# Two elementwise products exchanged between VectorE and GpSimd, and work moved across the edges of four stages

## The chip, the cores and the metric

One core of one Trainium2 chip runs the whole program in one launch. Its engines are TensorE (PE, with the weight loads shown apart as PEld), VectorE (DVE), ScalarE (ACT) and GpSimd (POOL); SyncE (SP) issues most DMAs. The metric is the device time of one execution in microseconds, lower is better.

## The reference

2048 tokens (8 x 256) of 512 numbers pass through four residual blocks, each on a layer norm of the rows:

```
x = x + wkv(layernorm(x), ctx)                      # a scan over 256 steps
x = x + moe16(layernorm(x))                         # latent experts, all 16 computed for each token
    acc += w[:, e] * ((xl @ rw1[e].T) * relu(xl @ rwg[e].T)**2 @ rw2[e].T);  out = shared + acc @ Wup.T
x = x + retention(layernorm(x), ctx)
    Q, K, V = x, ctx, ctx each @ Wh, per head;  A = max(|sum over batch of (Q K^T) * mask|, 1)
    O = A V;  Y = group norm of O's rows;  out = (relu(x @ wg) * Y) @ wo
x = x + ffn(layernorm(x))                           # shared experts + the 2 best of 16 routed ones
```

## The kernel before, in words

Tokens lie in 16 tiles of 128 (NT), taken as 4 groups (NG) of 4 tiles (GT), 512 tokens wide. The program is six stages, one function each, and all engines meet between them: a mix stage (0 to 230 us of the profile), the expert stage (`latent_moe_stage`, 231 to 505.5), `query_stage` (to 597.8), `attention_stage` (to 681), `output_stage` (to 750) and `route_stage` (to the end). Within a stage each engine has its own stream of instructions, written out by hand, and semaphores join them: an engine waits for a count that another one raises, and whatever stands behind in that engine's stream waits too. Products are made in three passes of split numbers: a value is copied to a rounded high part (`_hi`), the rest is subtracted to a low part (`_lo`), and `product` (L57) adds hi x hi, hi x lo and lo x hi in PSUM. So nearly every operand of PE has a ScalarE copy and a subtraction behind it.

*Expert stage* (L725). 16 experts of 8 steps each (4 groups, 2 halves of the hidden size); `n` counts the 128 steps. In a step PE makes a gate and an up product (`gate`, `up`, 2 PSUM banks each) and, four steps later (`DOWN_LAG`), adds the down product to `acc`. ScalarE takes relu and square of the gate (L823, L828); VectorE multiplies by `up` to `prod` (L865); GpSimd multiplies that by the token's weight for the expert to `hid` (L798); two steps later (`SPLIT_LAG`) ScalarE makes `hidp_hi` (L816) and VectorE `hidp_lo` (L856). In the sixth step of each expert VectorE also splits the next expert's weights (L852), and GpSimd's product of that step waits for it in so many words:

```
elif m % HALVES == DOWN_LAG + 1:
    pool.wait_ge(w_lo, e + i + 2)
```

SP loads an expert's weights and its row of token weights (`gates`) one pair of experts ahead.

*Query stage* (L1065). For each group: PE's `sums`, VectorE's norm of the rows, PE's turns (transposes through 2 banks, read by ScalarE and subtracted by VectorE, L1147), then 8 fills, PE products for 4 heads' queries and 4 chunks of the output gate (`outputs`). PE runs a group's sums, 6 fills of the group before, the group's turns and the last 2 fills of the group before.

*Attention stage* (L1201). For each of 4 heads: keys from the split context, value turns (L1401), score products, next head's keys, and the output product `o`, on PE in this order. VectorE does `values` (L1343), the next context, then `attention` (mask, absolute value, maximum, split), then the next keys and queries. GpSimd copies a head's weights from all heads' (`place_weights`). ScalarE copies `o` to its place in `queries` in 4 parts for each head (L1296).

*Output stage* (L1442). A group norm over each row: VectorE's statistics (L1004), GpSimd's power (L1001) that gives `rstd`, VectorE's rows `yn` (L1015). `w_out` is loaded at the stage's start by SP (L954), its high part made by ScalarE (L962) and its low part by GpSimd (L968). `Norm.on_pool` makes one group's factors.

*Route stage* (L1623). PE turns the normed rows (`x_turns`), makes logits (`logits_part`), turns them (`turn_logits`), and fills the time of VectorE's plan (which tokens go to which of 47 slots) with shared-expert products (`up_part`, `down_part`). Then the slots run to 1009 us, PE-paced, and the rest of the shared products ends the program. The rows of groups 0 to 2 are normed on ScalarE (L1057), those of group 3 on VectorE (L1061).

Of the kernel before, what the change touches and what calls it, by code (L numbers as in the profile page):

```python
# [40 lines left out]
LN_EPS = 1e-5  # L41
# [67 lines left out]
def is_last(g):  # L109

    return isinstance(g, int) and g == NG - 1
# [613 lines left out]
def latent_moe_stage(nc, kept, io):  # L725
# [9 lines left out]
    with ExitStack() as ctx:  # L735
# [44 lines left out]
        @block.gpsimd  # L780
        def _(pool):
            pool.memset(zeros[:, :], 0.0).then_inc(zeros_set, 1)
            clear(pool, kept.finished)

            def pair_of_experts(e, last=False):
                for m in range(2 * HALVES):
                    n = e * HALVES + m
                    i, g = m // HALVES, m % HALVES // HJ
                    if m % HALVES == 0:
                        pool.wait_ge(gates_loaded[i], e * 8 + 16)  # L790

                    if m % HALVES == DOWN_LAG + 1 and last and m > HALVES:
                        pool.wait_ge(query_w.lo_ready, 2)
# [8 lines left out]
            with pool.Fori(1, E0 // 2 - 1) as pair:  # L802
                e = 2 * pair
                pair_of_experts(e)
            pair_of_experts(E0 - 2, last=True)
# [43 lines left out]
        def _(dve):  # L849
# [4 lines left out]
            def lo(n, m):  # L854
                dve.wait_ge(hid_hi, n + 1)
                dve.tensor_tensor(hidp[1][:, m % 4], hid[:, m % 4], whole(hidp[0][:, m % 4]),  # L856
                                  ALU.subtract).then_inc(hid_lo, 1)

            def pair_of_experts(e, last=False):
                for m in range(2 * HALVES):  # L860
                    n = e * HALVES + m
                    dve.wait_ge(relu2_ready, n + 1)
                    dve.wait_ge(up_filled, n + 1)
                    wait_count(dve, hid_ready, n - 1)
                    dve.tensor_tensor(prod[:, m % 2], up_bank[m % 2][:, :], relu2[:, m % 2],  # L865
                                      ALU.mult).then_inc(prod_ready, 1)
                    if m >= SPLIT_LAG or not starts(e):
                        lo(n - SPLIT_LAG, m - SPLIT_LAG)
# [11 lines left out]
            for m in range(2 * HALVES - SPLIT_LAG, 2 * HALVES):  # L880
                lo((E0 - 2) * HALVES + m, m)
# [95 lines left out]
class Norm:  # L977
# [18 lines left out]
    def on_pool(self, pool, n):  # L996
# [9 lines left out]
    def meanvar_on_vector(self, dve, n, meanwhile=None):  # L1006
        for i in range(GT):
            wait_alone(dve, self.stats_ready, n * GT + i + 1, self.passed)
            dve.bn_aggr(self.meanvar[:, i, :], self.stats[:, i, :]).then_inc(self.meanvar_ready, 1)
        if meanwhile is not None:  # L1010
            meanwhile()
# [53 lines left out]
def query_stage(nc, kept, io):  # L1065
# [3 lines left out]
    with ExitStack() as ctx:  # L1069
# [12 lines left out]
        filled, read = sem("filled2"), sem("read2")  # L1082
        block = ctx.enter_context(nc.Block())
# [5 lines left out]
        def _(pool):  # L1089
            norm.pool_start(pool)  # L1090
            split.on_pool(pool, range(len(split.parts)))
            norm.on_pool(pool, 0)
            norm.on_pool(pool, 1)
            clear(pool, kept.finished)
            with pool.Fori(2, NG) as g:
                norm.on_pool(pool, g)
# [9 lines left out]
        def _(act):  # L1106
# [19 lines left out]
            outputs(NG - 1, range(FILLS))  # L1126

        @block.vector
        def _(dve):
# [21 lines left out]
            with dve.Fori(1, NG) as g:  # L1151
                rows(g)

        @block.tensor
        def _(pe):
# [31 lines left out]
            def both(g):  # L1187

                sums(g)
                outputs(g - 1, range(0, 6))  # L1190
                turns(g)
                outputs(g - 1, range(6, FILLS))
# [8 lines left out]
def attention_stage(nc, kept, io):  # L1201
# [6 lines left out]
    with ExitStack() as ctx:  # L1208
# [3 lines left out]
        w_head = mem.pair("head_w", [P, P])  # L1212
# [18 lines left out]
        ones_set, o_filled, o_read = sem("att_ones_set"), sem("o_filled"), sem("o_read")  # L1231
        block = ctx.enter_context(nc.Block())
# [1154 lines left out]
```

## Time and profile before

| | |
|---|---|
| median of 3 runs | 1067.31 us (1066.31 to 1068.91) |
| profiled execution | 1067.41 us, its span 1065.4 us |
| mean granted clock of PE | 0.962 of 2.4 GHz |
| busy: PE, PEld | 917.2 us (86%), 724.7 us (68%) |
| busy: VectorE, ScalarE, GpSimd | 719.5 us (68%), 478.1 us (45%), 377.8 us (35%) |

Busy time is that of instructions at work, not of waits. In windows, the clock is given as a share of full speed, and 0.50 is the lower of PE's two levels. In brackets behind a row of the timeline stands how long the engine was idle before it and whose work ended that idle time; `x4` stands for four like instructions drawn together, with their duration together.

### The profile page before, as it was taken

Reading aid. Unit: us, or ns where it says so; the run is one execution under the profiler, and the core shown is the slowest. Engines: PE = TensorE matmul, PEld = TensorE weight load, DVE = VectorE, ACT = ScalarE, POOL = GpSimd, SP = SyncE. Lnnn points to the kernel's source line nnn. Section 1 sums busy time; section 2 is a strip of 40 time slices with the busy share of each in tenths; the row PEclk is TensorE's granted clock in tenths of the full one; section 3 lists DMA queues with packets and bytes.
Section 4 is the critical chain, followed back from the end, with each engine's and each line's share of the span. In section 5 each row is a group of like instructions: output and inputs, shape, how many; then the busy total and the mean of one; then the engine's idle time right before and its main releaser. Section 6 shows DMA issues by size and latency. Waiting matters only on the chain. (4 is left out here: it accounts for less than half of the span.)

```text
span 1065.4 us, 14971 instructions
## 1 busy us (share of the span) xinstructions
PE 917.2 (86%) x4445; PEld 724.7 (68%) x4447; DVE 719.5 (68%) x1243; ACT 478.1 (45%) x842; POOL 377.8 (35%) x329
## 2 busy tenths in 40 slices
PE   1148677799999999998789798699889999999998
PEld 1137565678878778786577577577667777777686
DVE  5968989847677776777643477589767454545467
ACT  3425353348888888887233446245521111101121
POOL 4521020017877878776200000212401222222074
PEclk9998888899999999999799999889899999999999
DMA  6210200031322212120200120301312667764377
GB/s 214 93 40 1 70 1 0 1 135 64 109 76 86 108 54 108 65 97 0 70 1 1 39 80 1 118 3 40 119 67 103 208 225 251 246 215 135 109 234 240
DMA packets 36728, 101.90 MB, mean 96 GB/s; under 512 B 5121, under 2 KB 5633, under 8 KB 34113
## 3 DMA queue, kind: packets, MB, share of 16 engines
q1 hardware_dynamic: 22304, 66.49, 17.7%
q0 software_dynamic: 6320, 20.71, 6.5%
q10 hardware_dynamic: 8064, 14.21, 3.7%
q8 instruction: 20, 0.33, 0.1%
q14 instruction: 20, 0.16, 0.0%
HBM read 80.56 MB, written 20.84 MB: 95 GB/s over the span
## 5 line engine op out<-in xcount | busy, mean ns | idle before, releaser
L798 POOL TENSOR_TENSOR expert_hid<-expert_prod,expert_gates 128x512 f32<-128x512 f32 x128 | 206.4, 1618 | 64.1 <-DVE expert_w_lo L852 32.5
L865 DVE TENSOR_TENSOR expert_prod<-up,expert_relu 128x512 f32<-128x512 f32 x128 | 88.4, 691 | 80.2 <-ACT expert_relu L828 72.1
L1779 POOL DMA_INDIRECT route_rows<-xn_scratch,slot_token x47 | 44.7, 952 | 185.7 <-PE turn L2168 135.8
L856 DVE TENSOR_TENSOR expert_hidp_lo<-expert_hid,expert_hidp_hi 128x512 fp32r<-128x512 f32 x128 | 101.7, 795 | 0.1
L1831 ACT ACTIVATE route_rows<-up 128x256 f32<-128x256 f32 x47 | 18.1, 385 | 169.2 <-PE up L2181 169.2
L823 ACT ACTIVATE expert_relu<-gate 128x512 f32<-128x512 f32 x128 | 76.2, 595 | 32.1 <-PE gate L61 30.7
L816 ACT ACTIVATE expert_hidp_hi<-expert_hid 128x512 fp32r<-128x512 f32 x128 | 80.4, 628 | 20.8 <-POOL expert_hid L798 18.1
L2191 PE MATMUL row<-w_ring,route_rows 128*128 x188 | 88.3, 593 | 0.0
L828 ACT ACTIVATE expert_relu<-expert_relu 128x512 f32<-128x512 f32 x128 | 79.5, 621 | 0.1
L2017 DVE COPY route_rows<-row 128x512 f32<-128x512 f32 x47 | 32.5, 692 | 41.7 <-PE row L2191 41.7
L59 PE MATMUL out<-xnt_hi,w_front_hi 128*128 128x512 f32 x96 | 41.6, 433 | 18.4 <-issue 16.9
L274 POOL TENSOR_SCALAR vareps<-meanvar 128x4 f32<-128x4 f32 x8 | 6.5, 808 | 135.6 <-DVE meanvar L438 135.6
L59 PE MATMUL gate<-latent_p_hi,expert_w_hi 128*128 128x512 f32 x128 | 51.9, 406 | 1.5 <-DVE expert_prod L865 0.6
L910 PE MATMUL acc<-expert_hidp_hi,expert_w_hi 128*128 128x512 f32 x128 | 50.5, 395 | 3.0 <-DVE expert_hidp_lo L856 3.0
L910 PE MATMUL acc<-expert_hidp_hi,expert_w_lo 128*128 128x512 f32 x128 | 50.3, 393 | 0.0
L910 PE MATMUL acc<-expert_hidp_lo,expert_w_hi 128*128 128x512 f32 x128 | 50.1, 391 | 0.0
L60 PE MATMUL gate<-latent_p_lo,expert_w_hi 128*128 128x512 f32 x128 | 49.9, 390 | 0.0
L61 PE MATMUL gate<-latent_p_hi,expert_w_lo 128*128 128x512 f32 x128 | 49.9, 390 | 0.0
L59 PE MATMUL up<-latent_p_hi,expert_w_hi 128*128 128x512 f32 x128 | 49.9, 390 | 0.0
L61 PE MATMUL up<-latent_p_hi,expert_w_lo 128*128 128x512 f32 x128 | 49.9, 389 | 0.0
L60 PE MATMUL up<-latent_p_lo,expert_w_hi 128*128 128x512 f32 x128 | 49.8, 389 | 0.0
L333 ACT ACTIVATE xn<-x_rows,minus_mean_rstd,rstd 128x512 f32<-128x512 f32 x32 | 23.5, 804 | 55.1 <-POOL minus_mean_rstd L282 55.1
(374 smaller groups left out, 2451.3 us busy)
## 6 DMA issues: line engine op xcount, KB each, us to landing
expert_gates<-gate_scratch SPq DMA_DIRECT2D x16, 1024.0 KB, 5.4
y_scratch<-route_rows ACTq DMA_DIRECT2D x47, 256.0 KB
w_ring<-in_wrt_up SPq DMA_DIRECT2D x16, 512.0 KB, 3.9
w_ring<-in_wrt_down SPq DMA_DIRECT2D x16, 512.0 KB, 5.5
expert_raw<-in_experts SPq DMA_DIRECT2D x16, 384.0 KB, 3.0
x_rows<-in_x SPq DMA_DIRECT2D x4, 1024.0 KB, 5.2
ctx_t<-in_ctx_t SPq DMA_DIRECT2D x4, 1024.0 KB, 5.4
ctx_raw<-in_ctx_t SPq DMA_DIRECT2D x4, 1024.0 KB, 4.7
```

Of the source, the lines that this page charges most:

```text
L59: pe.matmul(out, w[0], x[0], start=first, stop=False)
L60: pe.matmul(out, w[0], x[1], start=False, stop=False)
L61: return pe.matmul(out, w[1], x[0], start=False, stop=last)
L798: pool.tensor_tensor(hid[:, m % 4], prod[:, m % 2], gates[:, i, g * GW:(g + 1) * GW], ALU.mult).then_inc(hid_ready, 1)
L816: act.activation(hidp[0][:, m % 4], hid[:, m % 4], ACT.Copy).then_inc(hid_hi, 1)
L823: act.activation(relu[:, m % 2], gate_bank[m % 2][:, :], ACT.Relu).then_inc(relu_done, 1)
L828: act.activation(relu2[:, m % 2], relu[:, m % 2], ACT.Square).then_inc(relu2_ready, 1)
L856: dve.tensor_tensor(hidp[1][:, m % 4], hid[:, m % 4], whole(hidp[0][:, m % 4]), ALU.subtract).then_inc(hid_lo, 1)
L865: dve.tensor_tensor(prod[:, m % 2], up_bank[m % 2][:, :], relu2[:, m % 2], ALU.mult).then_inc(prod_ready, 1)
L910: done = pe.matmul(acc[g][:, :], w[a][:, :], h[b], start=False, stop=False, skip_group_check=True)
L1779: pool.indirect_dma_start(rows[:, s % 2, :], None, kept.xn_dram, bass.IndirectOffsetOnAxis(slot_token[:, s:s + 1], 0)).then_inc(fetched[s ...
L2191: done = pe.matmul(row_bank[i][:, :], mid_t[i][:, j], w_ring[:, bass.ds(place, 1), CU + j * D:CU + (j + 1) * D] .rearrange("p o m -> p (o ...
```

## The change

In the expert stage `hid` and `hidp_lo` change engines: VectorE makes `hid` right behind `prod`, GpSimd makes the subtraction two steps later, and no engine but PE waits for `w_lo` any more. In the query stage seven fills stand ahead of the turns and one behind them; GpSimd places the first head's weights and ScalarE and VectorE split the first context between the last fills. In the attention stage SP loads the second head's context at the start, not behind the first one's split; the first head's score products and VectorE's `attention` go ahead of its value turns and `values`; the last head's four outputs come in another order, so that group 0 is complete after the second; VectorE then takes group 0's statistics and GpSimd its factors. In the output stage GpSimd waits for group 0's rows before it splits `w_out`. In the route stage ScalarE norms group 3's rows, `logits_part(3)` precedes `turn_logits(2)`, two row additions stand inside `place()`, and `up_part(1, (1,))` ahead of `sum_ids()`.

```diff
 # expert stage, GpSimd
-                    elif m % HALVES == DOWN_LAG + 1:
-                        pool.wait_ge(w_lo, e + i + 2)
-                    pool.wait_ge(prod_ready, n + 1)
-                    wait_count(pool, hid_lo, n - 3)
-                    pool.tensor_tensor(hid[:, m % 4], prod[:, m % 2], gates[:, i, g * GW:(g + 1) * GW],
-                                       ALU.mult).then_inc(hid_ready, 1)
+            def low(n, m):
+                pool.wait_ge(hid_hi, n + 1)
+                pool.tensor_tensor(hidp[1][:, m % 4], hid[:, m % 4], whole(hidp[0][:, m % 4]),
+                                   ALU.subtract).then_inc(hid_lo, 1)
...
 # expert stage, VectorE, behind prod
-                        lo(n - SPLIT_LAG, m - SPLIT_LAG)
+                    if m % HALVES == 0:
+                        dve.wait_ge(gates_loaded[i], e * 8 + 16)
+                    dve.wait_ge(prod_ready, n + 1)
+                    wait_count(dve, hid_lo, n - 3)
+                    dve.tensor_tensor(hid[:, m % 4], prod[:, m % 2], gates[:, i, g * GW:(g + 1) * GW],
+                                      ALU.mult).then_inc(hid_ready, 1)
...
 # query stage: GpSimd; ScalarE (VectorE subtracts to latp[1]); PE
+            for n in range(2):
+                pool.tensor_copy(kept.w_first[n][:, :], whole(kept.w_head[n][:, 0:P])).then_inc(first_placed, 1)
+                act.activation(latp[0][:, part], kept.ctx_raw[:, part], ACT.Copy).then_inc(ctx_hi, 1)
+                outputs(NG - 1, range(2 * g, 2 * g + 2))
-                outputs(g - 1, range(0, 6))
+                outputs(g - 1, range(FILLS - 1))
                 turns(g)
-                outputs(g - 1, range(6, FILLS))
+                outputs(g - 1, range(FILLS - 1, FILLS))
...
 # attention stage: GpSimd's end; VectorE's end; both engines' outputs
+            norm.pool_start(pool)
+            norm.factors_on_pool(pool, 0)
+            dve.wait_ge(o_read, (KD - 1) * 4 + 2)
+            for i in range(GT):
+                norm.stats_on_vector(dve, 0, i, kept.queries[:, :, i * P:(i + 1) * P])
+            norm.means_on_vector(dve, 0)
-                    s, half = n // 2, n % 2
+                    s, half = (n % 2, n // 2) if is_last_head(h) else (n // 2, n % 2)
 # attention stage, PE
             def head(h, more):
+                if not starts(h):
+                    turn_values(h)
                 pe.wait_ge(key_lo, h * NG + NG)
...
+                if starts(h):
+                    turn_values(h)
                 if more:
                     make_keys(h + 1)
 # output stage, GpSimd
-            norm.pool_start(pool)
-            norm.on_pool(pool, 0)
+            pool.wait_ge(norm.normed, GT)
             split.on_pool(pool, range(len(split.parts)))
 # route stage: ScalarE; VectorE; PE
             high_x(2)
+            normed_x(3)
-            normed_x(3)
+            low_x(2)
             members(0, best(0))
-            low_x(2)
+            low_x(3)
...
             logits_part(2)
+            logits_part(3)
             turn_logits(2)
-            logits_part(3)
             turn_logits(3)
...
-            up_part(1, (0,))
+            up_part(1, (0, 1))
             sum_ids()
```

## Rows read from the trace of the kernel before

**Rows 1.** windows: stretch us, busy PE PEld DVE ACT POOL, clock, DMA share, GB/s
```profile
231.00:505.60 274.60, 268.54 (x1155) 214.86 (x1152) 194.91 (x277) 226.52 (x405) 206.43 (x128) 0.99 0.23 87
...
750.20:820.60 70.40, 62.84 (x319) 50.08 (x320) 51.09 (x136) 24.80 (x41) 10.79 (x21) 0.95 0.21 77
...
820.60:1065.40 244.80, 239.06 (x1357) 180.59 (x1355) 131.00 (x196) 31.05 (x67) 76.40 (x77) 1.00 0.64 208
```

**Rows 2.** waits of the expert stage: waiting, releaser: us, times, longest
```profile
POOL expert_hid L798 <- DVE expert_w_lo L852: 32.5, 15, 2.2
```

**Rows 3.** timeline, expert stage: start, us, engine, line, operation, tiles, [idle before]
```profile
341.14 0.68 DVE L856 TENSOR_TENSOR expert_hidp_lo<-expert_hid,expert_hidp_hi 128x512 fp32r<-128x512 f32 x1
...
341.30 1.67 POOL L798 TENSOR_TENSOR expert_hid<-expert_prod,expert_gates 128x512 f32<-128x512 f32 x1 [0.36 <-DVE expert_prod L865]
...
344.00 0.95 DVE L852 TENSOR_TENSOR expert_w_lo<-expert_raw,expert_w_hi 128x768 fp32r<-128x768 f32 x1
...
345.46 1.54 DVE L856 TENSOR_TENSOR expert_hidp_lo<-expert_hid,expert_hidp_hi 128x512 fp32r<-128x512 f32 x1
...
348.42 0.19 PEld L59 LDWEIGHTS gate<-latent_p_hi,expert_w_hi 128*128 128x128 f32 x1 [0.50 <-DVE expert_prod L865]
...
350.60 0.39 PE L59 MATMUL gate<-latent_p_hi,expert_w_hi 128*128 128x512 f32 x1
...
352.64 0.39 PE L59 MATMUL gate<-latent_p_hi,expert_w_hi 128*128 128x512 f32 x1
...
365.12 0.19 PEld L59 LDWEIGHTS gate<-latent_p_hi,expert_w_hi 128*128 128x128 f32 x1 [0.50 <-DVE expert_prod L865]
```

**Rows 4.** one line's instructions, lines 798 and 865: ns shortest/median/longest
```profile
L798 POOL TENSOR_TENSOR expert_hid<-expert_prod,expert_gates x128: 1279/1675/1756, 234.3 to 499.2; 128x512 f32<-128x512 f32 x128
...
L865 DVE TENSOR_TENSOR expert_prod<-up,expert_relu x128: 682/692/693, 233.5 to 498.5; 128x512 f32<-128x512 f32 x128
```

**Rows 5.** timeline of PE in the query stage
```profile
534.82 0.41 PE L1168 MATMUL turn<-ident,xn 128*128 128x128 f32 x2 [1.32 <-DVE xn2t_lo L1147]
```

**Rows 6.** windows view of attention's first head
```profile
608.00:614.70 6.70, 6.01 (x29) 6.04 (x29) 5.12 (x12) 3.27 (x6) 0.00 (x0) 0.50 0.01 2
```

**Rows 7.** timeline of PE in attention's first head
```profile
608.69 1.94 PE L1401 MATMUL value<-ident,keys 128*128 128x128 f32 x8 [3.44 <-DVE valuep_lo L1343]
...
610.28 0.56 PE L59 MATMUL score<-queryp_hi,keyp_hi 128*128 128x256 f32 x1
...
617.84 0.44 PE L59 MATMUL key<-latent_p_hi,head_w_hi 128*128 128x512 f32 x1
...
621.00 0.40 PE L59 MATMUL o<-valuep_hi,attp_hi 128*128 128x512 f32 x1
```

**Rows 8.** timeline, end of attention and start of the output stage
```profile
677.41 0.60 ACT L1296 ACTIVATE queries<-o 128x512 f32<-128x512 f32 x1 [0.72 <-PE o L61]
...
681.04 2.47 DVE L1004 BATCH_NORM_STATS2 out_norm_stats<-queries 128x6 f32<-128x512 f32 x4 [6.77 <-PEq L1208]
...
684.27 1.04 POOL L1001 TENSOR_TENSOR out_norm_rstd<-out_norm_vareps,out_norm_minus_half 128x4 f32<-128x4 f32 x1
...
687.83 3.96 POOL L968 TENSOR_TENSOR w_out_lo<-route_rows,w_out_hi 128x512 fp32r<-128x512 f32 x3 [0.83 <-ACT w_out_hi L962]
...
693.58 1.92 DVE L1015 TENSOR_SCALAR yn<-queries,out_norm_meanvar,out_norm_rstd 128x512 f32<-128x512 f32 x4 [1.24 <-POOL out_norm_rstd L1001]
```

**Rows 9.** timeline of PE in the router
```profile
766.89 1.23 PE L2106 MATMUL turn<-ident,route_rows 128*128 128x128 f32 x8 [3.11 <-DVE xn3t_late_lo L1882]
...
779.43 0.50 PE L59 MATMUL up<-xn3t_early_hi,w_shup_hi 128*128 128x512 f32 x1 [0.32 <-DVE logits L1910]
...
798.29 0.50 PE L59 MATMUL row<-w_shdown_hi,hid5p_hi 128*128 128x512 f32 x1 [1.50 <-DVE x_rows L1894]
...
807.90 1.56 PE L2160 MATMUL plan<-route_rows,shared_w_raw 128*128 128x94 bf16 x32 [1.00 <-DVE route_rows L1982]
```

**Rows 10.** groups by line, ScalarE's rows of the router
```profile
L1057 ACT ACTIVATE route_rows<-x_rows,route_offset,route_rstd 128x512 f32<-128x512 f32 x12 | 8.8, 804 | 4.9 <-POOL route_offset L1054 4.9
```

More of the change, by code:

```diff
@@ L783, in _, with pair_of_experts @@
             clear(pool, kept.finished)
-            def pair_of_experts(e, last=False):
-                for m in range(2 * HALVES):
[L787 to L793, printed above, removed]
-                    elif m % HALVES == DOWN_LAG + 1:
-                        pool.wait_ge(w_lo, e + i + 2)
-                    pool.wait_ge(prod_ready, n + 1)
-                    wait_count(pool, hid_lo, n - 3)
-                    pool.tensor_tensor(hid[:, m % 4], prod[:, m % 2], gates[:, i, g * GW:(g + 1) * GW],
-                                       ALU.mult).then_inc(hid_ready, 1)
+            def low(n, m):
+                pool.wait_ge(hid_hi, n + 1)
+                pool.tensor_tensor(hidp[1][:, m % 4], hid[:, m % 4], whole(hidp[0][:, m % 4]),
+                                   ALU.subtract).then_inc(hid_lo, 1)
+            def pair_of_experts(e):
+                for m in range(2 * HALVES):
+                    if m >= SPLIT_LAG or not starts(e):
+                        low(e * HALVES + m - SPLIT_LAG, m - SPLIT_LAG)
             pair_of_experts(0)
-            with pool.Fori(1, E0 // 2 - 1) as pair:
+            with pool.Fori(1, E0 // 2) as pair:
                 e = 2 * pair
                 pair_of_experts(e)
-            pair_of_experts(E0 - 2, last=True)
+            for m in range(2 * HALVES - SPLIT_LAG, 2 * HALVES):
+                low((E0 - 2) * HALVES + m, m)
         @block.scalar
@@ L1152, in _ @@
                 rows(g)
+            for g in range(NG):
+                part = slice(g * GW, (g + 1) * GW)
+                dve.wait_ge(ctx_hi, g + 1)
+                dve.tensor_tensor(latp[1][:, part], kept.ctx_raw[:, part], whole(latp[0][:, part]),
+                                  ALU.subtract).then_inc(ctx_lo, 1)
         @block.tensor
@@ L1211, in attention_stage @@
         mask, ctx_raw, w_all, ctxp = kept.mask, kept.ctx_raw, kept.w_head, kept.latp
-        w_head = mem.pair("head_w", [P, P])
+        w_head = kept.w_first
         keys = sb("keys", [P, T])
@@ L1260, in ctx_parts @@
             def ctx_parts(h):
-                if starts(h):
-                    act.wait_ge(kept.ctx_loaded, 16)
-                else:
-                    act.wait_ge(ctx_loaded, h * 16)
+                act.wait_ge(ctx_loaded, h * 16)
                 wait_count(act, key_filled, h * NG)
@@ L1364, in head @@
             def head(h, more):
+                if starts(h):
+                    attention(h)
                 values(h)
@@ L1402, in head @@
                     done.then_inc(value_turned, 1)
+            def head(h, more):
+                if not starts(h):
+                    turn_values(h)
                 pe.wait_ge(key_lo, h * NG + NG)
@@ L1871, in _ @@
         def _(dve):
-            def normed_x(g):
-                dve.wait_ge(router.rstd_ready, g + 1)
-                for i in range(GT):
-                    dve.wait_ge(turned, (g - 2) * GT + i + 1)
-                    dve.wait_ge(row_stored[g % 2][i], 16)
-                    router.row_on_vector(dve, kept.x, g * GT + i, xn[g % 2][:, i, :])
             def low_x(g):
```

81 lines of the change are left out of this document (41 added, 40 removed).

## The prediction

> **What bounds the kernel now.** I read the busy table and the windows by stage first, then the waits and the timeline of each stage that the change touches. The profiled execution took 1067.41 us (span 1065.4, 2.0 around it), 0.1 above the median of the runs, 1067.31, so the sum below is made against 1067.4. TensorE (PE) bounds nearly everything: it is busy 268.54 of 274.60 us in the expert stage, 62.84 of 70.40 in the router before the slots, 239.06 of 244.80 from there to the end [rows 1]. So a cut in another engine's time counts only where PE waits for it: at most 6.06 us in the expert stage and 7.56 in the router. From 820.6 on PE's clock is 1.00 and DMA share 0.64, so what is won before the slots is kept to the end one to one.
>
> **Expert stage (gate product to VectorE, subtraction to GpSimd).** A step without a stall is 350.60 to 352.64, 2.04 us. An expert is eight steps, 16.32, but 348.42 to 365.12 is 16.70 [rows 3]: 0.38 lost in each. The waits name the chain: GpSimd's product is held by VectorE's weight split 15 times, 32.5 us in all [rows 2]. On the timeline the split takes 0.95 us at 344.00; GpSimd's late product then runs beside VectorE's `lo`, which takes 1.54 instead of 0.68; ScalarE and `prod` behind it come late, and PE's gate product starts at 348.42 after 0.50 of waiting for `prod`, as it does again an expert later [rows 3]. The change takes out the explicit wait behind the split.
>
> What it adds: VectorE keeps 128 instructions of two SBUF inputs and 512 columns, so its work per step is `prod` 0.69 [rows 4] and the gate product, priced by `lo` at 0.68 [rows 3]; GpSimd keeps one such instruction per step, priced by its product, 1.28 at the least and 1.68 in the median [rows 4]. These two still collide: `lo` from 341.14 and GpSimd's 1.67 from 341.30 end at 342.97, both done in 1.83 [rows 3]. Eight of these and the split are 8 x 1.83 + 0.95 = 15.6, under the 16.32 that PE needs, with 0.7 to spare per expert. `prod` then stands behind a gate product on VectorE that ends some 0.5 us before ScalarE's square is there (estimate, from the durations above laid out in a step of 2.04); the split delays the next two `prod` by about 0.4 and 0.1, and PE asks for a `prod` about 0.8 later than it ends. So PE's stall goes whole: 15 x 0.38 = **-5.7**, bounds 0 (all of it comes back as a collision) and -6.1 (all idle time of the stage). The added wait on `gates_loaded` now stands ahead of VectorE's queue, with `prod` and the split behind it; the loads are issued one expert ahead, so it costs nothing unless one is 16 us late.
>
> The Trainium skill ("SBUF — State Buffer", "Who interferes with whom") says more than the collision just read: the port that VectorE and GpSimd share is an exclusive lock, so the second instruction stands still until the first is done. The trace goes half that way: 1.83 for the two, where 0.68 and 1.28 one behind the other would be 1.96 [rows 3, 4]. By that rule the stage gains nothing (second rival).
>
> **Query stage.** Fill 6 goes ahead of the turns, 7 fills and 1 in place of 6 and 2. PE's idle 1.32 before a pair of turns ends on VectorE's split of the turn before it [rows 5], the round trip over two banks, which no order of fills changes. The one fill left after the turns covers that split, which is nearly done by then. The first head's two weight copies on GpSimd and the eight context instructions (4 ScalarE, 4 VectorE) run beside the last group's 8 fills of PE. I take **0**, bounds -0.5 and +0.5 (a fill behind a late split).
>
> **Attention, head 0.** Split context and weights are ready at the start, so the keys come some 2.1 us sooner. And the value turns, which waited 3.44 us until 608.69 [rows 7], no longer stand ahead of the score. So the score starts at about 606.0 instead of 610.28, -4.3. But PE then idles from about 602 to 606 with no turns between. Before, the clock was at 0.50 from 608.0 to 614.7 behind such a wait [rows 6], and I take it as low again: the score, 7.56 us (610.28 to 617.84), ends near 613 in place of 617.84. What ran under the score in the old order now comes after it: VectorE's masking of the second half (1.2), the value turns with their splits (2.9), then the next context. Output product o(0) came 3.16 after the score's end (617.84 to 621.00); now about 8.7 to 10.9 after: 621.7 to 623.9 against 621.00. Later heads are PE-bound and win nothing back. SP's load of the next context, now the first thing in its queue in this stage, is issued sooner and collides with nothing (DMA share 0.01 here [rows 6]); 0. Value taken: the middle of 0.7 and 2.9 and a little up, since the context of head 1 also stands behind the values: **+2.3**; bounds -1 (clock stays up) and +4.
>
> **End of attention, start of output.** In the new order the last head's group 0 is complete with the copy that ends at 678.01, and VectorE then runs 4 statistics (2.47), 4 short aggregations (about 0.4), GpSimd adds and takes the power (0.2 and 1.04) [rows 8]. The sum ends at 682.2 to 682.4, in place of a stage start at 680.98 to 681.04: the next stage starts about 1.4 to 1.65 later, since the stages meet in a barrier. What is won is that group 0's rows start at once. But the first rows of the output product also need `w_out`, whose load is issued at the stage's start: GpSimd's split of it begins at 687.83 and takes 3.96, GpSimd's factors of group 1 follow, and VectorE's `yn` at 693.58 waits 1.24 for them [rows 8]. All of these count from the start of the stage, so the statistics that are gone were not what ended last there. I take **+1.65**; bounds +3 and -4.3 (the statistics and power were on the path, whole).
>
> **Router.** PE stands 3.11 us until 766.89 for the last group's split, which stands behind VectorE's rows of group 3 [rows 9]. ScalarE makes such rows in 0.80 each [rows 10], 3.2 for four, from about 761, where it is free: turns start at about 763.7, as PE is free. With two logit products one behind the other, the short waits around turn_logits change from three to two of about 1, and the clock, which falls behind the 3.11 today, stays up; the shared product starts near 774.5 instead of 779.43, -4.8, bounds -3.1 (the wait alone) and -5.5. Two waits more go: 1.50 on `x_rows` at 798.29, as `add_rows(0, ...)` comes inside `place()`, and 1.00 at 807.90 on VectorE's rows of ids, as a product now stands ahead of it [rows 9]. Of these I count 1.4 and 1.0, as adding rows earlier delays VectorE's plan by the two additions: **-7.2**, bounds -5.0 and -7.56 (all of PE's idle time in the stage).
>
> **Sum:** -5.7 + 0 + 2.3 + 1.65 - 7.2 = -8.95; 1067.4 - 8.95 = 1058.5.
>
> **Rivals.**
>
> Better: the two moves cost nothing. The score's clock stays up in head 0 (-1) and the stage after starts with its rows ready at no later time (0): 1067.4 - 5.7 - 1 - 7.2 = 1053.5. For: the clock fell once, behind a 3.44 wait, and the new wait is no longer. Against: GpSimd's factors come serially after the last statistic, and nothing hides them.
>
> No gain in the expert stage: the port is held for whole instructions. Eight gate products and eight subtractions in a row and the split are 8 x (0.68 + 1.28) + 0.95 = 16.63 per expert, and with the waits between them the 16.70 of today; then 1067.4 + 0 + 2.3 + 1.65 - 7.2 = 1064.2. For: VectorE's 1.54 for a 0.68 instruction beside GpSimd's [rows 3]. Against: 1.83 for the pair. The lock of the Trainium skill ("SBUF — State Buffer", "Who interferes with whom") would make this case the likely one.
>
> Slower: VectorE falls in step with GpSimd. If `prod` waits out a GpSimd subtraction too, a step is 0.69 + 1.28 + 0.68 = 2.65 on VectorE against 2.04. Without the expert term the sum stands 3.25 under today, so it comes out slower from 0.025 us in each of the 128 steps on top of today's period. In the three steps behind each of 15 splits it is 15 x 3 x 0.61 = 27; added to the sum without the expert term, 1064.2 + 27, about 1091; in every step 78. For: GpSimd's hold of 2.19 per expert shows how one late instruction is handed on. Against: `prod` reads PSUM, and its 128 durations lie between 0.682 and 0.693: not one was held, though GpSimd was busy 206.43 of the stage's 274.60 us [rows 1, 4].
>
> **How the numbers follow.** Forecast 55% (own range 1055 to 1062), better 17%, no gain in the expert stage 15%, slower 10%, anything else 3%. 0.3% is 3.2 us, about what a measurement of this kernel can tell from no change: below 1064.1 is faster. Faster: 55 + 17 + half of 15, 0.80; same: the other half and the rest, 0.10; slower 0.10. The range reaches over the better case and the no-gain case: 1052.5 to 1064.5.
>
> **What would show it.** Expert stage: the distance between the same gate products of two experts at 16.3 instead of 16.7, no GpSimd wait on the split; a gate product of VectorE well over 0.7 would speak for the second rival, `prod` over 0.7 for the third. Attention: score start near 606, o(0) after 621.7 (counted from the stage's own start, 597.8). Output: a stage start 1.4 to 1.65 later against the last output copy, and the first output row as far behind it as today. Router: no PE wait over 1.2 before the shared product, which ends its last part ahead of the slots 7 us sooner. The prediction is wrong if the expert stage keeps its 274.6 us, or if the time is outside 1052.5 to 1064.5.

## The result

The changed kernel takes 1058.22 us (median of 4 runs, 1055.28 to 1058.80) against 1067.78 (4 runs): a ratio of 0.9907, 95% interval 0.9891 to 0.9922. Run once more later, it took 1060.21 (1059.23 to 1061.56, 4 runs), 0.9927 (0.9911 to 0.9944) of the kernel before. The forecast was 1058.5. The sum fits. In the two profiles of the changed kernel the expert stage, the query stage (in the second one) and the router's sum come within 0.2 us of their terms; attention cost 1.4 to 1.6 us more than its term, the passage from there to the output stage 0.4 less.

The windows of the changed kernel, cut where its stages meet (columns as in [rows 1]; the profiled execution took 1057.74 us, its span is 1056.0):

```profile
231.10:500.20 269.10, 264.18 (x1155) 216.65 (x1153) 204.29 (x277) 222.23 (x406) 187.19 (x129) 0.99 0.24 88
500.20:589.95 89.75, 79.69 (x352) 62.20 (x352) 41.99 (x84) 31.24 (x55) 10.89 (x15) 0.96 0.06 21
589.95:676.75 86.80, 71.36 (x400) 59.58 (x400) 57.06 (x128) 41.69 (x76) 2.13 (x9) 0.92 0.10 37
676.75:748.10 71.35, 57.57 (x256) 45.93 (x256) 57.09 (x119) 33.65 (x54) 22.65 (x34) 0.88 0.22 75
748.10:811.10 63.00, 60.81 (x318) 48.76 (x319) 46.25 (x132) 26.77 (x45) 10.62 (x21) 0.97 0.22 80
811.10:1056.00 244.90, 239.21 (x1357) 180.45 (x1355) 130.98 (x196) 31.00 (x67) 76.39 (x77) 1.00 0.65 209
```

Between the same events of PE, read off the timelines (us; in brackets the difference from before; "again" is the second profile of the changed kernel):

| from, to | before | changed | again | forecast |
|---|---|---|---|---|
| start, first gate product | 231.13 | 231.11 | 230.16 | 0 |
| first gate product, first sum of the query stage | 274.55 | 269.09 (-5.5) | 268.93 (-5.6) | -5.7 |
| first sum, first fill | 18.39 | 16.85 (-1.5) | 18.38 (0.0) | 0 |
| first fill, end of the last | 72.86 | 72.88 | 72.86 | 0 |
| last fill, last output product of attention | 83.17 | 86.82 (+3.7) | 87.10 (+3.9) | +2.3 |
| that, first row product of the output stage | 18.15 | 19.33 (+1.2) | 19.45 (+1.3) | +1.65 |
| that, first turn of the router | 52.17 | 52.06 | 52.25 | 0 |
| that, first turn of a slot | 70.17 | 62.99 (-7.2) | 63.07 (-7.1) | -7.2 |
| that, end | 244.77 | 244.87 | 245.20 | 0 |

The sum of the differences is -9.4 in the first profile and -8.0 in the second; most of what lies between them is the 1.5 in the line "first sum, first fill".

**The expert stage.** The waits of the changed kernel's expert stage, as in [rows 2]:

```profile
PEld gate L59 <- DVE expert_prod L855: 1.4, 3, 0.6
```

GpSimd's 32.5 us of waiting for the split are gone, and PE's weight loads wait for `prod` in 3 steps, 1.4 us in all. The timeline of VectorE around one weight split:

```profile
357.55 0.69 DVE L861 TENSOR_TENSOR expert_hid<-expert_prod,expert_gates 128x512 f32<-128x512 f32 x1
358.16 0.95 DVE L847 TENSOR_TENSOR expert_w_lo<-expert_raw,expert_w_hi 128x768 fp32r<-128x768 f32 x1
359.03 0.68 DVE L855 TENSOR_TENSOR expert_prod<-up,expert_relu 128x512 f32<-128x512 f32 x1
359.75 1.07 DVE L861 TENSOR_TENSOR expert_hid<-expert_prod,expert_gates 128x512 f32<-128x512 f32 x1
360.74 0.68 DVE L855 TENSOR_TENSOR expert_prod<-up,expert_relu 128x512 f32<-128x512 f32 x1
361.46 1.07 DVE L861 TENSOR_TENSOR expert_hid<-expert_prod,expert_gates 128x512 f32<-128x512 f32 x1
...
363.69 0.69 DVE L861 TENSOR_TENSOR expert_hid<-expert_prod,expert_gates 128x512 f32<-128x512 f32 x1 [0.19 <-POOL expert_hidp_lo L787]
```

and that of GpSimd there:

```profile
356.35 1.30 POOL L787 TENSOR_TENSOR expert_hidp_lo<-expert_hid,expert_hidp_hi 128x512 fp32r<-128x512 f32 x1 [0.96 <-ACT expert_hidp_hi L811]
358.17 3.81 POOL L787 TENSOR_TENSOR expert_hidp_lo<-expert_hid,expert_hidp_hi 128x512 fp32r<-128x512 f32 x2 [0.52 <-ACT expert_hidp_hi L811]
```

The two engines meet in two steps of eight: GpSimd's two subtractions behind the split take 3.81 in place of 2.6, VectorE's two gate products 1.07 each in place of 0.69. The two `prod` behind the split start 0.38 and 0.05 late against the step of 2.04, as estimated (0.4 and 0.1). In the other steps GpSimd subtracts while VectorE makes `prod`, and both run at their short durations. Over 114 steps the gate products are 2.040 us apart (245.94 to 478.50): PE lost nothing.

**The other stages** are shown with the experiments that tell their causes apart.

### The profile page after: what moved, and what is told of

Its sections match the earlier page's. It is cut to its first block and busy times, and to the rows that moved or that the text cites. A ratio compares the mean times of both kernels' runs of the same rounds, so it can differ in the third digit from the quotient of the medians.

```text
span 1056.0 us, 14966 instructions
## 1 busy us (share of the span) xinstructions
PE 912.8 (86%) x4445; PEld 725.0 (69%) x4447; DVE 722.9 (68%) x1239; ACT 475.0 (45%) x846; POOL 358.6 (34%) x329
## 5 line engine op out<-in xcount | busy, mean ns | idle before, releaser
L787 POOL TENSOR_TENSOR expert_hidp_lo<-expert_hid,expert_hidp_hi 128x512 fp32r<-128x512 f32 x128 | 187.1, 1467 | 79.3 <-ACT expert_hidp_hi L811 79.3
L861 DVE TENSOR_TENSOR expert_hid<-expert_prod,expert_gates 128x512 f32<-128x512 f32 x128 | 100.8, 788 | 7.4 <-POOL expert_hidp_lo L787 1.1
L2034 DVE COPY route_rows<-row 128x512 f32<-128x512 f32 x47 | 32.5, 692 | 37.8 <-PE row L2206 37.8
```

The costliest lines, as they stand in the source:

```text
L787: pool.tensor_tensor(hidp[1][:, m % 4], hid[:, m % 4], whole(hidp[0][:, m % 4]), ALU.subtract).then_inc(hid_lo, 1)
L861: dve.tensor_tensor(hid[:, m % 4], prod[:, m % 2], gates[:, i, g * GW:(g + 1) * GW], ALU.mult).then_inc(hid_ready, 1)
```

## The experiments

**1. The expert stage alone.**

```diff
-def latent_moe_stage(nc, kept, io):   # of the kernel before
+def latent_moe_stage(nc, kept, io):   # of the changed kernel
```

> The kernel before with the expert stage alone changed (gate product to VectorE, subtraction to GpSimd). Theory: the stage loses its 0.38 us per expert whatever the rest does, so the first product of the query stage starts 5.4 to 5.8 us sooner than 505.68, at about 500.1, and nothing hands it back. The query stage got 1.5 us shorter in the changed kernel, with a granted clock of 0.80 in place of 0.63 up to its first fill, and the same waits; if that is the clock, which fell in the last products of the expert stage there and on the query stage's first products before, this kernel shows it too: 5.5 + 1.5, about 1060.3. Rival: the query stage's own change (seven fills ahead of the turns) made the 1.5: then 18.4 us up to the first fill as before, about 1061.8. Rival for the whole: the gain is handed back by a later stage, about 1067.

Measured: 1062.58 us (5 runs), ratio 0.9953 (0.9934 to 0.9971). From the first gate product to the first sum 270.06 us in place of 274.55, and 232.65 in place of 238.24 over the 114 steps from the ninth gate product, 0.39 per expert. The stage gains its own sum. The stretch to the first fill took 18.40 us, so the 1.5 of the first profile did not come with this part.

**2. The kernel before without the hold.**

```diff
-                    if m % HALVES == DOWN_LAG + 1 and last and m > HALVES:
-                        pool.wait_ge(query_w.lo_ready, 2)
-                    elif m % HALVES == DOWN_LAG + 1:
-                        pool.wait_ge(w_lo, e + i + 2)
```

> The kernel before without GpSimd's explicit wait on VectorE's weight split; nothing changes engines. Theory A: the hold of 2.2 us, 15 times, is the cause of the stall, so its removal alone gives most of the gain: 8 x 1.83 + 0.95 = 15.6 us per expert on the two engines' shared work, under 16.32, so the stage is 4 to 5.5 us shorter, 1062 to 1063.5. Theory B: what matters is which engine has which product; without the hold GpSimd's product of 1.3 to 1.7 us meets the split in any case, VectorE's subtraction and split wait for it, and `prod` stands behind them in VectorE's order: 0 to 1 us, 1066.5 to 1067.5, or slower.

Measured: 1073.03 us (6 runs), ratio 1.0050 (1.0034 to 1.0065): slower than the kernel with the hold. Theory A is out; theory B named this outcome ("or slower") without a size. The 114 steps took 242.44 us, 4.2 more than before. Its timeline of VectorE, GpSimd and PE at one split:

```profile
346.57 1.67 POOL L794 TENSOR_TENSOR expert_hid<-expert_prod,expert_gates 128x512 f32<-128x512 f32 x1 [0.59 <-DVE expert_prod L861]
347.01 2.05 DVE L848 TENSOR_TENSOR expert_w_lo<-expert_raw,expert_w_hi 128x768 fp32r<-128x768 f32 x1
...
348.99 0.68 DVE L861 TENSOR_TENSOR expert_prod<-up,expert_relu 128x512 f32<-128x512 f32 x1
...
349.72 0.50 PE L59 MATMUL gate<-latent_p_hi,expert_w_hi 128*128 128x512 f32 x1 [0.40 <-DVE expert_prod L861]
```

GpSimd's product began 0.44 ahead of the split; the split then takes 2.05 where it takes 0.95 alone [rows 3], ending 0.81 after GpSimd's instruction; `prod`, 0.68 itself, stands behind it in VectorE's queue, and PE waits. So the hold was no mistake: it kept the split short and paid for it with a late GpSimd product. What the change does better, as these timelines read, is the order: `prod` and the gate product are done before the split, and what then waits is GpSimd's subtraction, which PE needs two steps later.

**3. The route stage alone.**

```diff
-def route_stage(nc, kept, io):   # of the kernel before
+def route_stage(nc, kept, io):   # of the changed kernel
```

> The kernel before with the route stage alone changed. Theory: the stage is its own sum; from its first turn to the first turn of the slots it takes 63.0 us instead of 70.2, so 7.2 less: 1060.2. The query stage stays at 18.4 us up to its first fill. Rival: part of the 7.2 is the clock at another point of its course (the stage began 2.3 us sooner in the changed kernel, and its first turns ran at full clock there): then only the waits that went, 3.08 + 0.68 + 0.68 + 0.31 + 1.50 + 1.00 less 1.84 and 0.2 that came, 5.2: 1062.2.

Measured: 1059.20 us (5 runs), ratio 0.9925 (0.9901 to 0.9949). From the stage's first turn to the first slot turn 64.02 us in place of 70.17, that is 6.15 less, between the two theories; in eight profiles with this stage it took 61.5 to 64.0, in four with the old one and no edit in it 70.2 to 71.4. The ratio stands for 8.0 us (5.4 to 10.6), more than the stage won, so the total is not the stage's alone: in the profiled execution the first stage, which has no edit, ended 3.6 us sooner than in that of the kernel before.

**4. One more GpSimd instruction per expert in the changed kernel.**

```diff
...
+                    if m % HALVES == DOWN_LAG + 1:
+                        pool.wait_ge(spare_done, e + m // HALVES + 1)
+                        pool.tensor_tensor(spare[:, :], spare[:, :], spare[:, :], ALU.subtract).then_inc(spare_done, 1)
```

> The changed kernel with one more GpSimd subtraction of 128x512 from SBUF in each expert, in the sixth step, on a buffer that nothing else reads. Theory A: VectorE and GpSimd share one port that one instruction holds until it is done; the work on it is 8 x 1.83 + 0.95 = 15.6 us per expert in 16.32, so a further 1.29 does not fit and the stage gets longer by about 0.5 us in each of 15 to 16 experts: 6 to 10 us, 1064 to 1068. Theory B: they are in each other's way only where they happen to meet, and GpSimd has room (8 x 1.30 + 1.29 = 11.7 in 16.32), PE still sets the step: 0 to 1.5 us, 1058 to 1060.

Measured: 1067.73 us (10 runs), the whole gain gone (ratio 1.0004, 0.9990 to 1.0019). The 114 steps took 240.77 us in place of 232.56: 0.576 per expert. Its waits, VectorE's weight split by line, and the extra instruction and the split on the timeline:

```profile
PEld gate L59 <- DVE expert_prod L860: 11.1, 17, 0.7
```

```profile
L852 DVE TENSOR_TENSOR expert_w_lo<-expert_raw,expert_w_hi 128x768 fp32r<-128x768 f32 x15 | 26.9, 1795 | 0.0
```

```profile
344.84 1.53 POOL L798 TENSOR_TENSOR expert_spare<-expert_spare 128x512 f32<-128x512 f32 x1
...
345.39 1.79 DVE L852 TENSOR_TENSOR expert_w_lo<-expert_raw,expert_w_hi 128x768 fp32r<-128x768 f32 x1
```

Theory A's sum, 8 x 1.83 + 0.95 + 1.29 - 16.32 = 0.56 per expert, is close to what was measured. But the trace does not show a port that is full all the time. The extra instruction starts 0.55 us ahead of the split, which takes 1.80 and ends 0.81 after it, the meeting of experiment 2 once more; the gate products behind it take up to 1.07, and PE loses its time in the two steps behind the split (2.47 and 2.18 us, medians). In the other six it keeps 2.04; there five gate products take 0.69, and GpSimd is idle 0.7 to 1.0 ahead of four of its eight subtractions, 58 us in the stage. So it is shown that a GpSimd instruction that starts just ahead of the split costs the whole gain, though GpSimd has idle time for it; whether one in another step would cost as much was not tried, and theory B is not excluded there.

**5. The first head in its old order.**

```diff
-                if starts(h):
-                    attention(h)
                 values(h)
...
+                turn_values(h)
                 pe.wait_ge(key_lo, h * NG + NG)
...
-                if starts(h):
-                    turn_values(h)
                 if more:
                     make_keys(h + 1)
```

> The changed kernel with the first head's old order (value turns ahead of the score, `values` and the next context ahead of `attention`), the ready context and weights kept. Theory: the new order alone costs what the stage lost, since turns, splits and next context come after the score and PE then makes the second head's keys at half clock. From the last fill to the first output product: 24.06 us before, less 1.2 for keys that start at once, less 0.95 for keys split sooner, so 21.9 in place of 27.81; the total falls by 5 to 6, to 1052.3 to 1053.2. Rival: what the old order gives, the clock takes or a later head hands back (18.4 us each): 1057 to 1059.

Measured: 1054.57 us (4 runs), ratio 0.9880 (0.9863 to 0.9896), 3.7 under the changed kernel's first median. The timeline of PE in the changed kernel's first head:

```profile
598.78 0.58 PE L59 MATMUL score<-queryp_hi,keyp_hi 128*128 128x256 f32 x1 [3.55 <-DVE keyp_lo L1338]
...
606.85 1.06 PE L1417 MATMUL value<-ident,keys 128*128 128x128 f32 x8
609.07 1.29 PE L1417 MATMUL value<-ident,keys 128*128 128x128 f32 x8 [1.16 <-DVE valuep_lo L1351]
612.48 0.77 PE L59 MATMUL key<-latent_p_hi,head_w_hi 128*128 128x512 f32 x1 [2.12 <-issue]
...
617.74 0.54 PE L59 MATMUL o<-valuep_hi,attp_hi 128*128 128x512 f32 x1
```

its windows there:

```profile
598.78:606.85 8.07, 8.06 (x49) 8.07 (x49) 1.57 (x4) 0.00 (x0) 0.00 (x0) 0.65 0.00 0
612.48:617.74 5.26, 5.26 (x13) 4.02 (x13) 2.98 (x6) 2.38 (x5) 0.00 (x0) 0.50 0.40 137
```

and the timeline of the kernel with the old order:

```profile
599.94 1.29 PE L1414 MATMUL value<-ident,keys 128*128 128x128 f32 x8 [3.44 <-DVE valuep_lo L1351]
600.99 0.36 PE L59 MATMUL score<-queryp_hi,keyp_hi 128*128 128x256 f32 x1
...
606.57 0.44 PE L59 MATMUL key<-latent_p_hi,head_w_hi 128*128 128x512 f32 x1
...
609.73 0.39 PE L59 MATMUL o<-valuep_hi,attp_hi 128*128 128x512 f32 x1
```

In the new order the score starts 7.55 us after the first key product and the output product 18.96 after the score's start; in the old one, with the same ready context, 9.36 and 8.74. The score's own start is 1.8 later, everything behind it 10 sooner: value turns and splits lie under work that is there anyway, the next keys follow the score without a wait. From the last fill to the first output product it is 19.41 us, 2.5 less than expected; 2.0 of these are the score's, which took 5.58 at a clock of 1.00 where it had taken 7.56 at 0.70 in the kernel before, behind the same wait of 3.44, and no run shows why. To the last output product it is 80.0 against 86.8, as the later heads took 60.6 in place of 59.0. The median came down by 3.7 against the changed kernel's first median and by 5.6 against its second. Such totals carry the first stage too, which no kernel changes and which ends anywhere from 227.5 to 232.9 in the twelve profiles beside that of the kernel before.

**6. Value turns in two halves.**

```diff
-                if not starts(h):
-                    turn_values(h)
+                turn_values(h, range(2) if starts(h) else range(NG))
                 pe.wait_ge(key_lo, h * NG + NG)
...
+                    turn_values(h, range(2, NG))
                 if more:
                     make_keys(h + 1)
 # VectorE; ScalarE likewise
+                    values(h, range(2))
+                    ctx_parts(h + 1)
+                    attention(h)
+                    values(h, range(2, NG))
```

> The changed kernel with the first head's value turns in two halves: groups 0 and 1 while PE waits 3.55 us for the split keys, groups 2 and 3 behind the score; VectorE and ScalarE split those values and the second head's context while the score runs. Theory: what followed the score was work that had room ahead of it and under it; the score starts at the same 7.55 us behind the first key, ends 5.6 to 8.1 later, two groups of turns (1.2) and the next keys (3.2) follow without a wait, the first output product 4.4 after the score's end: 18.9 to 21.4 us from the last fill in place of 27.81, total 1049.3 to 1051.8. Rival: the gain stops at what the old order gives, 21.9 (total 1052.3), because GpSimd's weight copies and VectorE's values delay the second head's keys; or at 1057 to 1059, if the later heads hand it back.

Measured: 1053.95 us (4 runs, 1049.38 to 1054.97), ratio 0.9856 (0.9831 to 0.9881); from the last fill to the first output product 21.22 us, at the far end of what was expected, and the total 2 above it. Its timeline of PE:

```profile
601.92 0.58 PE L59 MATMUL score<-queryp_hi,keyp_hi 128*128 128x256 f32 x1 [2.68 <-DVE keyp_lo L1344]
...
610.29 1.06 PE L1426 MATMUL value<-ident,keys 128*128 128x128 f32 x8
...
614.29 0.39 PE L59 MATMUL o<-valuep_hi,attp_hi 128*128 128x512 f32 x1
```

Output product 4.0 after the score's end: the work did fit into the idle time. But the score itself took 8.37 at a clock of 0.63 (5.6 to 8.1 was expected), behind the wait of 2.68 that stayed. On the whole stage it is no better than the old order (80.2 against 80.0 us), the amount that the rival gave but not by its reason: the second head's keys were not late.

**7. GpSimd's factors of group 0 behind the meeting of the engines.**

```diff
             norm.pool_start(pool)
-            norm.factors_on_pool(pool, 0)
 # output stage, GpSimd; VectorE waits for rstd_ready ahead of group 0's rows
+            norm.factors_on_pool(pool, 0)
             pool.wait_ge(norm.normed, GT)
```

> The changed kernel with GpSimd's factors of group 0 at the start of the output stage, not ahead of the meeting of the engines; VectorE's statistics stay in the attention stage. Theory: the output stage's pace is set by the load and split of w_out, counted from the stage's start, so the first output row comes 19.34 - 1.55 = 17.8 us after the last output product instead of 19.34, though the first turn comes no sooner than 3.2 after it; total 1056.7. Rival: the rows of group 0 are on that path: the first output row stays at 19.3 after the last output product, total 1058.2.

Measured: 1057.01 us (4 runs), ratio 0.9907 (0.9883 to 0.9932): the total can't tell it from the changed kernel, the trace can. The timeline at the edge in the changed kernel:

```profile
679.32 1.92 DVE L1010 TENSOR_SCALAR yn<-queries,out_norm_meanvar,out_norm_rstd 128x512 f32<-128x512 f32 x4 [1.87 <-PEq L1217]
...
685.90 4.16 POOL L960 TENSOR_TENSOR w_out_lo<-route_rows,w_out_hi 128x512 fp32r<-128x512 f32 x3 [0.51 <-ACT w_out_hi L954]
...
691.42 1.91 DVE L1010 TENSOR_SCALAR yn<-queries,out_norm_meanvar,out_norm_rstd 128x512 f32<-128x512 f32 x4 [2.48 <-POOL out_norm_rstd L993]
...
696.08 0.69 PE L59 MATMUL row<-w_out_hi,zp_hi 128*128 128x512 f32 x1
```

and with the factors later:

```profile
675.84 1.04 POOL L993 TENSOR_TENSOR out_norm_rstd<-out_norm_vareps,out_norm_minus_half 128x4 f32<-128x4 f32 x1
...
682.41 4.16 POOL L960 TENSOR_TENSOR w_out_lo<-route_rows,w_out_hi 128x512 fp32r<-128x512 f32 x3 [0.69 <-ACT w_out_hi L954]
...
687.92 1.92 DVE L1010 TENSOR_SCALAR yn<-queries,out_norm_meanvar,out_norm_rstd 128x512 f32<-128x512 f32 x4 [2.48 <-POOL out_norm_rstd L993]
...
692.59 0.78 PE L59 MATMUL row<-w_out_hi,zp_hi 128*128 128x512 f32 x1
```

The last output product ended at 676.75 and 674.51: the first row product comes 19.33 after it in the changed kernel, 18.08 here. Group 0's rows wait for GpSimd here and nothing after them is later, since VectorE's second `yn` waits for factors that stand behind GpSimd's split of `w_out` in either case. In all thirteen profiles of this study the first row product starts 4.7 us after that `yn`.

**8. Both of 6 and 7.** 

> The two foregoing edits together (value turns in halves; factors at the start of the output stage). Theory: they stand in separate stages and add: 18.9 to 21.4 us from the last fill to the first output product, 17.8 from the last output product to the first output row; total 1047.8 to 1050.3. Rival: only the larger one counts: 1049.3 to 1051.8.

```diff
 # the diffs of 6 and 7 together
+                turn_values(h, range(2) if starts(h) else range(NG))
...
+            norm.factors_on_pool(pool, 0)
             pool.wait_ge(norm.normed, GT)
```

Measured: 1048.26 us (4 runs, 1046.59 to 1053.24), ratio 0.9833 (0.9806 to 0.9859): the fastest kernel of the study, ahead of the changed one (0.9907, 0.9891 to 0.9922). 19.97 us from the last fill to the first output product, 17.86 from the last of these to the first row product: both expected stretches. So the two add as stretches; the total shows it less well. The profile of this kernel is 8.4 us shorter than that of 6, of which 2.0 are the stretch that edit 7 moves and 3.2 the first stage, which no edit touches.

**9. The middle alone.** The expert stage and the route stage of the kernel before in the changed kernel:

```diff
-def latent_moe_stage(nc, kept, io):   # of the changed kernel; route_stage likewise
+def latent_moe_stage(nc, kept, io):   # of the kernel before
```

> The changed kernel with the expert and the route stage as before: only the query, attention and output stages are changed. Theory: these three together cost time. In five profiles with the new middle, from the last fill to the last output product it took 85.8 to 86.8 us against 83.2 before, in the two of them with the new order and no other edit there, and the first output row came 19.3 to 19.9 after that against 18.15; the query stage gains nothing. So 2.6 to 3.6 and 1.2 to 1.7 longer: 1071.3 to 1072.8. Rival: the middle is neutral and the two other parts only add less than their sum: 1066.5 to 1068.5.

Measured: 1070.61 us (9 runs), ratio 1.0029 (1.0015 to 1.0043), 2.4 above the 1068.25 of its comparison and a little under the theory's 1071.3. So three of the change's stages together cost time. With 1 and 3 the parts add up: 0.9953 + 0.9925 + 1.0029 - 2 = 0.9907, the ratio of the whole; as each part is known to about 0.002, and the second measurement of the whole gave 0.9927, the match to the last digit is chance.

**10. The router's rows on ScalarE alone.**

```diff
             high_x(2)
+            normed_x(3)
             logits_copy(1)
...
             low_x(1)
-            normed_x(3)
```

> The kernel before with ScalarE, not VectorE, making the last group's four normed rows of the route stage, and nothing else changed. Theory: the wait of 3.08 us goes with them and nothing takes its place, as PE is free only when the rows are there; with the wait goes the half clock behind it (0.6 of 1.5 to 1.6 us elsewhere): the first shared product comes 24.4 to 26 us behind the stage's first turn in place of 29.0, the total is 1062.8 to 1064.4. Rival: VectorE's selection of the first group's experts, which then stands ahead of its subtractions, is the next thing to hold the turns: 0.5 to 1.5 us less, 1066 to 1067.

Measured: 1065.07 us (7 runs), ratio 0.9971 (0.9957 to 0.9986); the stage's head took 26.47 us in place of 29.01, a little more than the theory's 26, and the total lies between theory and rival. Its timeline of PE:

```profile
763.11 1.22 PE L2106 MATMUL turn<-ident,route_rows 128*128 128x128 f32 x8 [0.63 <-DVE xn3t_late_lo L1883]
...
770.40 0.50 PE L59 MATMUL plan<-xn3t_late_hi,w_route_hi 128*128 128x512 f32 x1 [0.49 <-DVE xn3t_late_lo L1883]
```

The 3.11 [rows 9] go, and VectorE's subtractions hold PE twice, 0.63 and 0.49, 1.12 together, which is the rival's mechanism and within its 0.5 to 1.5. In the changed kernel, with `low_x` and `logits_part(3)` moved too, neither wait is there.

**11. The changed kernel again**, without an edit.

> The changed kernel once more. Theory: its first profile had a granted clock of 0.80 from the first product of the query stage to the first fill, and 16.86 us; four other profiles with the same query stage had 17.8 to 18.45. So this one takes about 18.3 there, 91.2 from that product to the last fill, and the gain of 1.5 in that stage was not the change's. Rival: it is the change's, 16.9 again.

Measured: 1060.21 us (4 runs). From the first sum to the first fill, the window of the first profile and that of the second:

```profile
500.20:517.05 16.85, 11.18 (x40) 7.97 (x41) 12.16 (x24) 4.56 (x8) 6.32 (x7) 0.80 0.32 109
```

```profile
499.09:517.47 18.38, 12.95 (x41) 9.74 (x42) 12.15 (x24) 4.56 (x8) 6.32 (x7) 0.62 0.28 100
```

The same instructions and the same work of every other engine, with a clock of 0.80 and 0.62: the 1.5 us were the clock's, not the change's.

## Why the prediction came out

**Expert stage, -5.7: right, in size and cause.** -5.5 and -5.6 in the two profiles, -4.5 from the first gate product on in the stage alone, where the first steps ran slower, and -5.6 over its 114 steps. The later of two meeting instructions stands until the earlier is nearly done: the split of 0.95 us ends 0.81 after GpSimd's product in experiment 2. The lock of the Trainium skill ("SBUF — State Buffer", "Who interferes with whom"), by which it stands until the other's end, agrees with this to 0.14 us. The second rival failed on its own sum, not on the lock: it added two full durations to 1.96, and the measured pair of 1.83 leaves 0.7 per expert. Its sign did show, a gate product of 1.07 in two steps of eight, but the delay was worked off before PE asked for `prod`. The third rival never came: `prod` stayed at 0.68 to 0.69 in every kernel looked at.

**Query stage, 0: right**, though the first profile showed -1.5. Without the second profile and the 17.4 to 18.5 us of the other kernels it would have been written down as a gain of the fills.

**Attention, +2.3: right in direction and mechanism, too small in the changed kernel's two profiles (+3.7 and +3.9).** Two sizes were off. The score started 7.98 after the stage's start, as said (-4.5 against -4.3), but ended later than the sum had it: 606.0 + 7.56 is 613.6, not the 613 that was used, and the score took 8.07 at a clock of 0.65, where the 7.56 came from this row of the kernel before:

```profile
610.28:617.84 7.56, 7.56 (x50) 7.56 (x49) 5.49 (x12) 2.80 (x6) 0.00 (x0) 0.70 0.28 91
```

That is 0.9 of the miss. The other 0.6 lies behind the score: +2.3 stands for an output product 10.3 after the score's end, and it came 10.9 after, the upper end of the stated 8.7 to 10.9, as the second head's keys took 5.26 at 0.50 (3.16 before [rows 7]) behind the idle 1.16 and 2.12. Both sizes hang on the clock: in the middle alone it was 0.81 over the same 8.07 us from the score's start, and the stretch grew by 1.7. Over all profiles without another edit to the first head, the stretch takes 84.9 to 87.1 us in five with the new order and 83.2 to 84.8 in five with the old one, +2.5 between the means.

**End of attention, +1.65: right in mechanism, a little too large.** The next stage started 1.6 later against the last output product, as forecast, though the forecast's own figures, 682.2 to 682.4 against 680.98 to 681.04, make it 1.2 to 1.4. From there to the first row product it took 0.4 less, which the forecast put at nothing: +1.2 and +1.3. GpSimd's first instruction for group 1's factors, before and in the changed kernel:

```profile
691.75 0.68 POOL L998 TENSOR_SCALAR out_norm_vareps<-out_norm_meanvar 128x4 f32<-128x4 f32 x1
```

```profile
690.04 0.22 POOL L990 TENSOR_SCALAR out_norm_vareps<-out_norm_meanvar 128x4 f32<-128x4 f32 x1
```

The 0.46 between them is the 0.4. Group 0's factors, gone from ahead of GpSimd's split, gave nothing: the split waits for ScalarE's `w_out_hi` before (0.83 [rows 8]) and after (0.51). In six profiles with this edge the stretch took 19.2 to 19.9, in five with the old one 18.2 to 18.9, +1.2 between the means.

**Router, -7.2: the sum right, its parts not.** The head, from the stage's first turn to the first shared product, was to gain 4.8 and gained 6.05, more than its bound of 5.5; the rest was to gain 2.4 and gained 1.1. The window of the head in the kernel before, then in the changed kernel, with the one behind its first shared product:

```profile
750.42:779.43 29.01, 24.23 (x128) 19.58 (x128) 21.75 (x76) 14.44 (x25) 8.44 (x18) 0.88 0.20 73
```

```profile
748.14:771.10 22.96, 20.92 (x128) 17.00 (x129) 16.99 (x72) 16.93 (x29) 8.07 (x18) 1.00 0.26 93
771.10:775.10 4.00, 4.00 (x11) 3.17 (x12) 1.65 (x15) 0.00 (x0) 0.00 (x0) 0.57 0.00 0
```

```profile
769.58 0.41 PE L2138 MATMUL up<-ident,hid 16*128 16x16 f32 x4 [0.74 <-ACT hid L1837]
771.10 0.50 PE L59 MATMUL up<-xn3t_early_hi,w_shup_hi 128*128 128x512 f32 x1 [1.11 <-DVE logits L1925]
```

The last of these views is PE's timeline at the head's end. PE's idle time in the head fell by 2.7, and its busy time by 3.3, as the head ran at 1.00 in place of 0.88; of the second the forecast had only a part. The low clock came behind the head, after the two waits that PE still has there, and PE's busy time behind the head grew by 1.3 (38.60 to 39.91). In the kernel with the factors later (experiment 7), the same four microseconds:

```profile
767.86:771.86 4.00, 4.00 (x18) 3.15 (x19) 1.66 (x15) 0.87 (x2) 0.00 (x0) 1.00 0.00 0
```

There PE made 18 products in place of 11, and the stage took 61.5 us, not 63.0: 8.7 less than before and beyond the bound of 7.56, which counted PE's idle time alone. The two waits of 1.50 and 1.00 went as forecast.

So the errors of attention (1.4 to 1.6 too little cost) were met by its end (0.4 too much) and, in the first profile, by a query stage that gained 1.5 by its clock. Stretches change by as much from one execution to the next with no edit in them, so the forecast's closeness to 0.3 us is in part luck: the second median of the same kernel lies 1.7 above it.

## What to carry to other kernels

Where instructions of two engines held each other up here, it paid to put the one whose result is due last on the slower engine and to let it be the one that waits; the explicit hold only moved the wait, and taking it out alone cost about 5 us. A reordering that starts a product sooner must be priced by what ran beside and under it in the old order: here a score 4.5 us sooner cost 3.7. A bound made of idle time alone is too tight where the clock is below 1.00 and can rise. And ask of each stage's gain whether it shows in a second profile of the same kernel.

## What was not expected

Where two kernels run the same instructions with the same waits, TensorE's clock can still differ: 1.00 and 0.57 over four microseconds behind the same 1.11 us wait, 0.80 and 0.62 at the head of the query stage. One such stretch is worth 1.5 us, half the smallest change that a measurement of this kernel can tell from none. What decides it in these stretches was not tried and stays open.
